# Row maxima of five attention heads from 16-row stacks of queries and keys

**Profile.** The page is one execution under the profiler, slowest core; times in us unless marked ns, Lnnn a source line. Parts: engine busy times, 40 slices in busy tenths (PEclk is TensorE's granted clock), DMA queues, the critical chain, the costliest instruction groups (busy, mean ns, idle before and its releaser), DMA issues.

```text
span 347.2 us, 4417 instructions; the slowest of 8 cores (344.1 to 347.2 us)
## 1 busy us (share of the span) xinstructions
PE 294.7 (85%) x1633; PEld 167.1 (48%) x1638; DVE 280.6 (81%) x449; ACT 215.1 (62%) x250; POOL 129.1 (37%) x67
## 2 busy tenths in 40 slices
PE   5898999797567989897788778768899998999991
PEld 4455756553122434641111111137444776999990
DVE  2859768579999999999999999965213897999975
ACT  1228793467265979387888888856528894367221
POOL 2831300249995000009778779962910000000000
PEclk9899999999968999999999999999679999999998
DMA  6999100002899200000000000000005100000001
GB/s 186 334 329 332 54 1 2 0 1 109 164 121 123 29 3 1 1 3 1 0 2 2 0 2 0 0 1 2 0 0 198 47 0 2 0 3 2 0 2 60
DMA packets 6729, 18.36 MB, mean 53 GB/s; under 512 B 786, under 2 KB 1202, under 8 KB 6706
## 3 DMA queue, kind: packets, MB, share of 16 engines
q1 hardware_dynamic: 6708, 18.09, 20.4%
HBM read 15.95 MB, written 2.13 MB: 52 GB/s over the span
## 4 chain that ended last, share of the span: by engine, by line
PE 52%; DVE 30%; ACT 7%; issue 6%; POOL 2%; DMA 2%; DVEq 0%; SPq 0%; ACTq 0%; POOLq 0%
PE U L595 9%; PE U L825 9%; PE U L612 8%; PE U L712 8%; DVE ring L1001 6%; DVE ring L1055 6%; DVE U L1007 5%; PE U L779 5%; PE U L785 3%; DVE ring L1137 2%; PE U L696 2%; DVE adjN L984 2%; DMA early_sb<-early 2%; PE U L628 2%; PE U L821 2%
## 5 line engine op out<-in xcount | busy, mean ns | idle before, releaser
L1055 DVE SCALAR_TENSOR_TENSOR ring<-pm,col,U 128x1024 f32<-128x1024 f32 x64 | 77.7, 1276 | 3.9 <-PE U L595 3.6
L509 ACT ACTIVATE ring<-ring 128x1024 f32<-128x1024 f32 x64 | 67.7, 1057 | 14.4 <-DVE ring L1055 8.2
L825 PEld LDWEIGHTS U<-stacks,ring 128*128 128x128 f32 x512 | 58.0, 192 | 2.4 <-issue 2.1
L445 ACT ACTIVATE ring<-U 128x1024 bf16<-128x1024 f32 x48 | 45.9, 1024 | 20.3 <-DVE mx L999 10.9
L825 PE MATMUL U<-stacks,ring 128*128 128x129 f32 x512 | 58.0, 276 | 0.0
L595 PE MATMUL U<-stacks 97*128 97x512 bf16 x128 | 37.5, 384 | 15.0 <-DVE ring L1055 14.4
L696 PE MATMUL U<-adjN,misc 128*128 128x512 bf16 x124 | 37.0, 399 | 13.3 <-DVE mx L1007 11.2
L415 POOL TENSOR_TENSOR pm<-m,adjT 128x1024 f32<-128x1024 f32 x8 | 19.0, 2369 | 56.3 <-DVEq L1045 56.2
L1001 DVE TENSOR_TENSOR ring<-ring 128x1536 bf16<-128x1536 bf16 (+2 forms) x40 | 36.3, 919 | 0.6
L712 PE MATMUL U<-ring,va 128*32 128x512 f32 x256 | 33.9, 604 | 1.5 <-ACT ring L509 1.5
L612 PE MATMUL U<-adjT,hN 128*128 128x512 f32 x64 | 31.7, 620 | 3.7 <-ACT hN L440 3.7
(11 more groups left out here) (168 smaller groups left out, 429.0 us busy)
## 6 DMA issues: line engine op xcount, KB each, us to landing
adjT<-adj_cols SPq DMA_DIRECT2D x8, 512.0 KB, 11.0
adjN<-adj_rows SPq DMA_DIRECT2D x8, 512.0 KB, 17.6
stacks<-scratch_qk_parts SPq DMA_DIRECT2D x12, 256.0 KB, 13.5
scratch_qk_parts<-misc SPq DMA_DIRECT2D x2, 768.0 KB, 3.7
misc<-scratch_rho SPq DMA_DIRECT2D x3, 512.0 KB, 7.4
late_sb<-late SPq DMA_DIRECT2D x1, 906.0 KB, 19.5
xin<-x_tiles SPq DMA_DIRECT2D x2, 256.0 KB, 3.3
ring<-w_rows SPq DMA_DIRECT2D x1, 512.0 KB, 19.4
```

The costliest lines, as they stand in the source:

```text
L445: freed(nc.scalar.activation(dst, u[:, :], ACT.Copy), *key)
L509: nc.scalar.activation(ring[:, n % RING, :], ring[:, n % RING, :], ACT.Exp).then_inc(weights, 1)
L825: return pe.matmul(acc_of(h, t), ring[:, j, t * P:(t + 1) * P], vals[:, j, h, :], start=(j == 0 and t in (0, 3, 6)), stop=(j == T - 1), sk ...
L1055: ins = V.scalar_tensor_tensor(ring[:, n % RING, :], pm[:, bass.ds(sign[h] + (j % 2) * 2 * N, N)], wabs[:, h:h + 1], u[:, :], ALU.mult, AL ...
```

**Old kernel.**

| | before |
|---|---|
| times of 3 executions, us | 350.24, 363.39, 367.09 (median 363.39) |
| profiled execution: time, us | 349.05 |
| profiled execution: span of the slowest core, us | 347.2 |
| TensorE (PE) busy | 294.7 us, 85% |
| VectorE (DVE) busy | 280.6 us, 81% |
| ScalarE (ACT) busy | 215.1 us, 62% |
| GpSimd (POOL) busy | 129.1 us, 37% |
| chain that ended last, by engine | PE 52%, DVE 30%, ACT 7%, issue 6% |

**Task.**

```python
h = jnp.maximum(_layernorm(x, axis=-1), 0.0)
x = x + _L2_gnn_ref(h, adj, adj, ...)

def _L2_gnn_ref(h, edge, adj_mask, W_q, W_k, W_v, W_e, W_o):
    H = 8; HD = 16
    q = (h @ W_q.T).reshape(b, n, H, HD).transpose(0, 2, 1, 3)
    k = (h @ W_k.T).reshape(b, n, H, HD).transpose(0, 2, 1, 3)
    v = (h @ W_v.T).reshape(b, n, H, HD).transpose(0, 2, 1, 3)
    edge_bias = jnp.einsum('bij,h->bhij', edge, W_e[:, 0])
    scores = jnp.einsum('bhid,bhjd->bhij', q, k) / math.sqrt(HD) + edge_bias
    scores = jnp.where(adj_mask[:, None], scores, -jnp.inf)
    attn = jax.nn.softmax(scores, axis=-1)
    ...
```

**Change tried.** Two of the twelve transfers that build the stacks, those of the high part's first block (rows 0 to 15 of `qs` and of `ks`), go ahead of the others: as soon as VectorE has written the high part of the keys and ScalarE that of the queries, both go to DRAM and come back. The row maxima of heads 3 to 7 read these 16 rows; heads 0 to 2 still read key copies, and the copies for heads 3 to 7 are no longer made. The other parts and blocks follow as before.

```diff
--- before.py
+++ after.py
@@ -71,6 +71,7 @@
     use(3, "maxT", 1)
 
     FOLDS = 6
+    KEYED = 3
     fold_order = []
     for h in range(H):
         fold_order += [(h - 1, 1), (h - 1, 2), (h, 0), (h - 1, 3), (h - 1, 4), (h - 1, 5)] if h else [(h, 0)]
@@ -234,6 +235,10 @@
         parts_ready = sem("parts_ready")
         parts_out = sem("parts_out")
         k_head = sem("k_head")
+        high_q = sem("high_q")
+        high_k = sem("high_k")
+        high_out = sem("high_out")
+        high_stacked = sem("high_stacked")
         stacked = sem("stacked")
         folded = sem("folded")
         shift_out = sem("shift_out")
@@ -328,15 +333,26 @@
             sp.dma_start(ring[:, 2, :], w3_rows_in).then_inc(w3v_loaded, 16)
 
 
+            Q_ORDER, K_ORDER = (0, 0, 0, 1, 1, 2), (0, 1, 2, 0, 1, 0)
+
+            def stack(s, i):
+                src = scratch[s].rearrange("k (h d) n -> k d h n", h=H)
+                return sp.dma_start((qs, ks)[s][i * HD:(i + 1) * HD, :, :], src[(Q_ORDER, K_ORDER)[s][i]])
+
+            sp.wait_ge(high_k, 1)
+            sp.wait_ge(high_q, 1)
+            for s in (1, 0):
+                sp.dma_start(scratch[s, 0], parts[:, s, 0, :]).then_inc(high_out, 16)
+            sp.wait_ge(high_out, 32)
+            for s in (1, 0):
+                stack(s, 0).then_inc(high_stacked, 16)
             for s in range(2):
                 sp.wait_ge(parts_ready, s + 1)
-                sp.dma_start(scratch[s].rearrange("k r n -> r k n"), parts[:, s, :, :]).then_inc(parts_out, 16)
+                sp.dma_start(scratch[s, 1:PARTS].rearrange("k r n -> r k n"), parts[:, s, 1:PARTS, :]).then_inc(parts_out, 16)
             sp.wait_ge(parts_out, 32)
-            for s, dst in ((0, qs), (1, ks)):
-                src = scratch[s].rearrange("k (h d) n -> k d h n", h=H)
-                order = (0, 0, 0, 1, 1, 2) if s == 0 else (0, 1, 2, 0, 1, 0)
-                for i, k in enumerate(order):
-                    sp.dma_start(dst[i * HD:(i + 1) * HD, :, :], src[k]).then_inc(stacked, 16)
+            for s in range(2):
+                for i in range(1, 6):
+                    stack(s, i).then_inc(stacked, 16)
             for c in range(2):
                 wait_read(sp, "maxT", c)
                 sp.dma_start(shifts[c * 4 * N:(c + 1) * 4 * N].rearrange("(k p) -> k p", p=P), mrow[:, c, :]).then_inc(shift_out, 16)
@@ -486,7 +502,7 @@
             to_sbuf_halves(hT, "hT", 2)
 
             u = wait_full(act, "q")
-            nc.scalar.activation(parts[:, 0, 0, :], u[:, :], ACT.Copy, scale=SCALE)
+            nc.scalar.activation(parts[:, 0, 0, :], u[:, :], ACT.Copy, scale=SCALE).then_inc(high_q, 1)
             freed(nc.scalar.activation(tmpT[:, :], u[:, :], ACT.Copy, scale=SCALE), "q")
 
             u = wait_full(act, "v")
@@ -689,11 +705,16 @@
 
             made("q")
             for h in range(H):
-                pe.wait_ge(k_head, h + 1)
+                if h < KEYED:
+                    pe.wait_ge(k_head, h + 1)
+                    queries, keys = parts[:, 0, 0, :], kh[h]
+                else:
+                    pe.wait_ge(high_stacked, 32)
+                    queries, keys = qs[0:HD, h, :], ks[0:HD, h, :]
                 for t in MAX_ORDER:
                     u = wait_free("max", h, t)
                     for i in range(NH):
-                        last = pe.matmul(half(u, i), parts[:, 0, 0, t * P:(t + 1) * P], half(kh[h], i), start=True, stop=t < DIRECT)
+                        last = pe.matmul(half(u, i), queries[:, t * P:(t + 1) * P], half(keys, i), start=True, stop=t < DIRECT)
                     if t >= DIRECT:
                         if h == 0:
                             pe.wait_ge(mask_ready, t + 1)
@@ -716,7 +737,7 @@
                     last.then_inc(tile_used, HG)
 
 
-            pe.wait_ge(stacked, 192)
+            pe.wait_ge(stacked, 160)
             pe.wait_ge(ones_row, 1)
             made("v")
             wait_free("pv", 0)
@@ -977,7 +998,8 @@
             sign += [dve.value_load(signi[0:1, h:h + 1], min_val=0, max_val=N) for h in range(H // 2, H)]
 
             u = wait_full(dve, "k")
-            own(V.tensor_copy(parts[:, 1, 0, :], u[:, :]))
+            V.tensor_copy(parts[:, 1, 0, :], u[:, :]).then_inc(high_k, 1)
+            dve.wait_ge(high_k, 1)
 
             def head_keys(*heads):
                 for h in heads:
@@ -1022,13 +1044,9 @@
                     fold(h - 1, 1)
                     fold(h - 1, 2)
                 else:
-                    head_keys(2, 3)
+                    head_keys(2)
                 direct_max(h, 1)
                 fold(h, 0)
-                if h == 0:
-                    head_keys(4, 5)
-                if h == 1:
-                    head_keys(6, 7)
                 if h:
                     fold(h - 1, 3)
                     fold(h - 1, 4)
```

**Effect.** Change in run time: +7.1%.

The change made the kernel slower: the ratio of its time to the time before is 1.071, with a 95% interval of 1.0646 to 1.0774.

What follows compares the result with a forecast made beforehand. The prediction took VectorE to bound the row maxima stage, with TensorE waiting. Removing 8.6 us of copies, less 3.5 us given back, about 5 us, was to bring 349.05 us to 344.5 us, range 339 to 358 us.

Steps and rivals of the forecast that it cites:

- What bounds the stage: Stage of the row maxima: VectorE sets the pace with row maxima, folds and masked key copies, while TensorE waits for it.
- The strongest other way: Heads 3 to 7: 16-row matmuls lower TensorE's clock, time about 368 us; slower by over 2% in all: 0.09.
- Its price: 12 us a head: Heads 3 to 7 at TensorE's lower clock: its work doubles, each head takes some 12 us rather than 7.
- The gain: 8.6 us of copies less 3.5 given back, about 5 us: Copies of heads 4 to 7 save 8.6 us; head 3, moved beside GpSimd, takes about 10.3 us, giving back 3.5.
- GpSimd's end at 108.7 us whatever VectorE does: Row maxima stage: GpSimd's own work ends at about 108.7 us (104.62 plus 4.11), independent of VectorE.
- The stacks in time: Ahead of head 3: first two transfers start at about 76 us, median 13.5 us, wanted only at about 99 us.

**Why the prediction was wrong.**

**The main cause.** The row maxima of five heads now multiply 16 rows of queries and keys in place of 128, and from there on TensorE has only its lower clock: 0.51 from 97 to 165 us, while it was busy for 66.45 of these 68 us. A head takes 13.24 us in place of 6.5 to 7.2 (the last four before), TensorE sets the pace where VectorE had done so, and the stage grows from 71.0 to 94.4 us. So the profiled execution took 375.09 us where 344.5 had been forecast. The number that shows the cause: with 16 rows the kernel took 372.9 us and with 128 rows of the same two tiles, nothing else changed, 345.2 us, its clock at 1.00 or soon back there.

**What bounds the stage: right of before, wrong of after.** The prediction said that VectorE sets the pace and TensorE waits for it. That held in the kernel before, and holds with the copies gone as long as the matmuls read 128 rows. The step that failed was the silent one in the sum, which put nothing for it: that the new matmuls cost what the old ones did. Singly they do. At the higher clock the shortest 16-row matmul took 371 ns, against 376 for one of 128 rows. The Trainium skill says as much of a single matmul on 32 rows ("TensorE: Matmul & The Clock Gate", section "Why this matters for your kernels"); this case's trace agrees, on 16 rows. But with the 16-row matmuls TensorE lost its higher clock, and so the mask matmuls between them became slower too: 620 ns on average, against a median of 380 before.

**The strongest other way: named, and given 0.09.** The prediction did name the fall of the clock with 16 rows, at 12 us a head and 368 us, and gave 0.09 to all ways of being slower by over 2%. It gave no reason for so low a chance. What the kernel before showed could not settle it: its clock fell after waits and came back under work on 128 rows (0.50 from 100 to 101 us and 1.00 from 103 to 105 us, TensorE busy throughout), and no row read from it showed matmuls on so few rows. The Trainium skill, on the same page and in the same section, advises keeping TensorE busy without a break for full speed. With 128 rows no run here speaks against that; with 16 rows a TensorE busy throughout fell to the lower clock, in the run in which all eight heads read 16 rows, on six of eight cores with no wait ahead of the fall. There the measurement decides.

**Its price: 12 us a head, measured 13.24.** What was missing is the change of row count itself. A head has 14 pairs of matmuls; ahead of 12 of them the row count changes between 16 and 128, and there the weight load is not hidden behind the matmuls, as the lines in the last part show. At the lower clock a pair without such a change follows the last after 0.86 us and one with it after 0.96. Twelve times 0.96 and two times 0.86 are 13.24.

**The gain: 8.6 us of copies less 3.5 given back, about 5 us. Right.** With the copies gone and 128 rows read, the kernel was 4.6 us faster (345.2 against a median of 349.8). The mechanism was as told: head 3 moved up beside GpSimd's work, by 6.8 us where 8 had been assumed, and took 10.34 us (100.68 to 111.02 in that run) where 10.3 had been forecast.

**GpSimd's end at 108.7 us whatever VectorE does: not quite.** In that same run it came at 112.31 us (108.20 plus 4.11), with the stage starting 0.8 us later. So some 2.8 us of it are GpSimd's own delay beside a VectorE that now folds where it had copied: single steps of GpSimd's grew, one from 2.34 to 2.94 us. It cost little: head 4 took 7.20 us, against 7.22 before.

**The stacks in time: right.** The first matmul that read them was released by VectorE, after a wait of 1.93 us, not by a transfer.

**What stays open.** How the loss of 23 to 28 us divides between the clock and the unhidden weight loads was not run apart: no run has 16-row matmuls at the higher clock throughout. By the pairs the clock is by far the larger. At the higher clock pairs follow every 0.43 us without a change of row count and every 0.53 with one, so a head would take 7.2 us there, an estimate, against 13.24; the loads are 1.2 of either. Nor is it shown what about these matmuls lets the clock fall, the few rows or the changes of row count that come with them: no run has one without the other. One stretch of the changed kernel, in the last part, speaks against the changes alone, and shows that 97 rows need not cost the clock. No row count between 16 and 97 was tried.

**What to carry to other kernels.**

A matmul of 512 columns that reads 16 rows is no cheaper than one that reads 128, and a stage of them can cost the clock of everything between them; before thinning the contraction in a stage in which TensorE is nearly the bound, measure one stage of it and read the granted clock. Zeros in full rows are not the same as rows left out: the masked keys before were zero in 112 of 128 rows, and the clock was at 1.00 with them (115 to 145 us). When a step that limits a stage is taken away by changing the form of another engine's work, price that engine's work anew, even where its count and its columns stay.

**What the runs showed of the hardware that was not expected.**

A change of row count between neighbouring matmuls lays the weight load bare. These are timelines at the higher clock, with weight loads (PEld); the first of the run with all eight heads on 16 rows, the second of core 3 of the run with 128 rows:

```profile
74.77 0.11 PEld L722 LDWEIGHTS U<-adjN,identB 128*128 128x128 bf16 x2 [0.42 <-issue]
74.78 0.61 PE L722 MATMUL U<-adjN,identB 128*128 128x512 bf16 x2
75.31 0.11 PEld L717 LDWEIGHTS U<-misc 16*128 16x128 bf16 x2 [0.42 <-issue]
75.31 0.60 PE L717 MATMUL U<-misc 16*128 16x512 bf16 x2
75.84 0.11 PEld L722 LDWEIGHTS U<-adjN,identB 128*128 128x128 bf16 x2 [0.42 <-issue]
```

```profile
97.67 0.59 PE L722 MATMUL U<-adjN,identB 128*128 128x512 bf16 x2
97.88 0.31 PEld L717 LDWEIGHTS U<-misc 128*128 128x128 bf16 x2
98.10 0.59 PE L717 MATMUL U<-misc 128*128 128x512 bf16 x2
98.32 0.31 PEld L722 LDWEIGHTS U<-adjN,identB 128*128 128x128 bf16 x2
```

With 128 rows on both sides the next load runs during the matmul before it, and a pair of matmuls follows the last every 0.43 us (97.67 to 98.10). Between 16 and 128 rows the load sits idle for 0.42 us and starts only with its own matmuls, and pairs follow every 0.53 us (74.78 to 75.31).

At the lower clock it is the same: pairs follow every 0.86 us with 128 rows on both sides (first two lines, of the kernel before, its clock at 0.50) and every 0.96 between 16 and 128 rows (last two, of the changed kernel).

```profile
100.12 1.06 PE L701 MATMUL U<-adjN,identB 128*128 128x512 bf16 x2
100.98 1.06 PE L696 MATMUL U<-adjN,misc 128*128 128x512 bf16 x2
...
141.09 1.03 PE L717 MATMUL U<-stacks 16*128 16x512 bf16 x2
142.05 1.03 PE L722 MATMUL U<-adjN,identB 128*128 128x512 bf16 x2
```

Bare weight loads alone need not cost the clock. In the attention blocks of the changed kernel matmuls on 97 rows (L611) alternate with others on 128 rows (L733, 32 columns of weights); there, too, the load sits idle and starts with its own matmuls, and the clock is at 1.00 from 180 to 250 us. These matmuls differ in more than their rows, and TensorE is busy for 56.99 of the 70 us, so this is a hint and no proof.

```profile
183.73 0.16 PEld L733 LDWEIGHTS U<-ring,va 128*32 128x32 f32 x8 [0.42 <-issue]
183.73 1.06 PE L733 MATMUL U<-ring,va 128*32 128x512 f32 x8
...
180.00:250.00 70.00, 56.99 (x327) 10.48 (x326) 66.44 (x56) 57.62 (x56) 57.92 (x22) 1.00 0.00 1
```

A busy TensorE can be held at 1.2 GHz by what it is given: with 16-row matmuls between 128-row ones the clock of the changed kernel stayed at 0.50 from 98 us to the end of head 7, and rose only at about 169 us, in the run of 36 full 128-row matmuls that comes after the stage and four matmuls on 97 rows.
